# Expert lookup: the lower halves of the weighted column one-hots move from VectorE to GpSimd

## The chip, the cores and the metric

One core of one Trainium2 chip runs the whole program. The metric is the device time of one execution in microseconds (us); the time before is the median of three runs. Engines are named as in the profile: PE (TensorE matmul), PEld (its weight load), DVE (VectorE), ACT (ScalarE), POOL (GpSimd), SP (SyncE).

## The reference, cut to what matters

The program is a two-layer network on 4096 tokens of 256 features. The change lies in the last part, a product-key lookup of experts. For each token and each of 8 heads, the 16 best of 64 row keys and the 16 best of 64 column keys are combined to the best 16 of all pairs, and these 16 experts are read from two tables:

```python
sx, ix = jax.lax.top_k(sim[0], TOPK)
sy, iy = jax.lax.top_k(sim[1], TOPK)
all_scores = (sx[..., :, None] + sy[..., None, :]).reshape(B, N, HEADS, TOPK * TOPK)
all_indices = (ix[..., :, None] * NUM_KEYS + iy[..., None, :]).reshape(B, N, HEADS, TOPK * TOPK)
scores, pk = jax.lax.top_k(all_scores, TOPK)
indices = jnp.take_along_axis(all_indices, pk, axis=-1)
h = jnp.einsum('bnd,bnhkd->bnhk', xn, table_down[indices])
h = jax.nn.gelu(h, approximate=False) * jax.nn.softmax(scores, axis=-1)
out = jnp.einsum('bnhk,bnhkd->bnd', h, table_up[indices])
```

Only 4096 rows of each table can be reached, so the kernel does not gather: it multiplies each tile of 128 tokens with the whole down table, weighs the result with a matrix of softmax weights that is zero at experts not chosen, and multiplies that with the whole up table.

## The kernel before, in words

`lookup_experts` (from line 1467 on) handles 32 tiles of 128 tokens in a software pipeline: in step i the program finds the keys of tile i, spreads the choice of tile i-1 into one-hots, and finishes tile i-2. Steps 0 to 2 and the last four are written out, the ones between are a loop. Each engine has its own instruction queue, whose order is the order of the code; engines meet at semaphores (`Count` objects such as `c_tc`, waited for with `wait(engine, count, tile, k)`).

The matrix of weights for one tile is the product of two one-hots, summed by TensorE. An expert number is split into a row (0 to 127) and a column (0 to 31). `A` holds for each token and each of its 128 choices the one-hot of the row (f16). `B` holds the one-hot of the column times the softmax weight, as two f16 halves, upper (`B[:, 0]`) and lower (`B[:, 1]`), whose sum is the weight to more bits. TensorE's `pick` multiplies `A` with both halves of `B` into `ps_pick`.

VectorE's step i, in order: `find(i)` (lines 1770 to 1839: the top keys by MAX8, FIND_INDEX8 and MATCH_REPLACE8, the pairs, their decoding), into which `split(i-1)` (line 1767, `high`, read by TensorE to turn the choice) and the eight `apply` operations of tile i-2 (line 1847, `G` times `ps_pick`) are put; then `weigh(i)`; last `spread_out(i-1)` (lines 1849 to 1866). The latter has seven operations on 128x4096 f16 each: line 1855 the column one-hot into `B[:, 0]`, line 1858 that times the lower weights (`wlX`) into `B[:, 1]`, line 1859 that times the upper weights (`whX`) in place, and line 1861, four times, a quarter of the row one-hots `A`. The last of these raises `c_ab`, for which TensorE waits before `pick`.

TensorE's step i: the down matmuls of tile i-2 (line 1605), a first turn (1612, 1616), the rest of the turn after `high` (1620 to 1626), `pick` of tile i-2 in pieces (1593) with the key similarities of tile i+1 (1582) and a sum of offsets (1642) between them, then the up matmuls of tile i-2 (1656), which wait until all of `G` has been weighed. ScalarE makes the gelu (1683), widens the turned choice and weights into `rowX`, `colX`, `whX`, `wlX` (1698 to 1703, raising `c_tt` and `c_tc`), and the gate (1712).

GpSimd's step i has four small operations and a store: `s_t` times the gate (1724) and the sum into `x_t` (1726) for tile i-3, the differences of key numbers `rise` (1729), the store of the output (1733), and the scores less the best, `e` (1736), which waits for `c_top`. VectorE raises `c_top` right ahead of line 1826, its next operation.

Of the kernel before, what the change touches and what calls it, by code (L numbers as in the profile page):

```python
# [7 lines left out]
ALU = mybir.AluOpType  # L8
# [3 lines left out]
P = 128  # L12
# [1294 lines left out]
JJ = 32  # L1307
RL = 16
JL = 8
# [149 lines left out]
def lookup_experts(nc, mem, d, m):  # L1459
# [4 lines left out]
    t = Memory(nc, mem.sems)  # L1464
# [14 lines left out]
    whT, whX, wlX = t.sb("whT", [P, P], F16), t.sb("whX", [P, P, JL], F16), t.sb("wlX", [P, P, JL], F16)  # L1479
    A = t.sb("A", [P, P, P], F16)  # L1480
    B = t.sb("B", [P, 2, P, JJ], F16)
# [27 lines left out]
    c_tt = Count(mem, "rows_columns_widened", 1, 1)  # L1509
    c_tc = Count(mem, "choice_copied", 1, 1)  # L1510
    c_ab = Count(mem, "one_hots_made", 1)
    c_h = Count(mem, "down_summed", NH)
    c_g = Count(mem, "gelu_done", NH, 2)
    c_p = Count(mem, "weights_spread", NP)
# [12 lines left out]
    def wait(eng, c, i, k):  # L1527
        v = c.at(i, k)
        if not isinstance(v, int) or v > 0:
            eng.wait_ge(c.sem, v)  # L1530

    def stages(i, peeled):

        if not peeled:
            return True, True, True, True, True
        return i < NT, 1 <= i <= NT, 2 <= i <= NT + 1, i + 1 < NT, i >= 3

    def run(eng, step, first=0):

        for i in range(first, 3):  # L1540
            step(i, True)
        with eng.Fori(3, NT - 1) as i:
            step(i, False)
        for i in range(NT - 1, NT + 3):
            step(i, True)

    with nc.Block() as block:
        @block.sync
        def _(sp):
            def load_xs(i):  # L1550
                wait(sp, c_sims, i - 1, 1)
                sp.dma_start(xs[:, :, :], d["xgT"][:, :, bass.ds(i * P, P)]).then_inc(c_xs.sem, 16)

            def step(i, peeled):
                keys, spread, finish, ahead, close = stages(i, peeled)
                if finish:
                    wait(sp, c_h, i - 3, NH)
                    sp.dma_start(xh[:, :, :], d["xgT"][:, :, bass.ds((i - 2) * P, P)]).then_inc(c_xh.sem, 16)
                if ahead:
                    load_xs(i + 1)  # L1560
                if finish:
                    wait(sp, c_k, i - 2, 0)
                    sp.dma_start(x1[:, :], x1_t[:, bass.ds(i - 2, 1), :]).then_inc(c_rows.sem, 16)
                    sp.dma_start(s1[:, :], s1_t[:, bass.ds(i - 2, 1), :]).then_inc(c_rows.sem, 16)

            load_xs(0)
            run(sp, step)
            wait(sp, c_k, NT, 0)
# [148 lines left out]
        @block.gpsimd  # L1717
        def _(pool):
            def step(i, peeled):
                keys, spread, finish, ahead, close = stages(i, peeled)  # L1720
                if close:
                    wait(pool, c_oc, i - 3, 1)
                    wait(pool, c_rows, i - 3, 32)
                    nc.gpsimd.tensor_tensor(s1[:, :], s1[:, :], gate[:, :], ALU.mult).then_inc(c_fin.sem, 1)
                    wait(pool, c_fin, i - 3, 1)
                    nc.gpsimd.tensor_tensor(x1[:, :], x1[:, :], s1[:, :], ALU.add).then_inc(c_fin.sem, 1)
                if keys:
                    wait(pool, c_key, i, 1)
                    nc.gpsimd.tensor_tensor(rise[:, :, :, :], key[:, :, 1:, :], key[:, :, 0:TOP, :],
                                            ALU.subtract).then_inc(c_rise.sem, 1)  # L1730
                if close:
                    wait(pool, c_fin, i - 3, 2)
                    pool.dma_start(out_t[:, bass.ds(i - 3, 1), :], x1[:, :]).then_inc(c_k.sem, 16)
                if keys:
                    wait(pool, c_top, i, 1)
                    nc.gpsimd.tensor_tensor(e[:, :, :], best[:, :, :], best[:, :, 0:1].broadcast_to([P, PH, TOP]),
                                            ALU.subtract).then_inc(c_below.sem, 1)

            pool.wait_ge(zeroed, 1)
            run(pool, step)  # L1740

        @block.vector
        def _(vec):
            v = nc.vector
# [6 lines left out]
            ch = Chain(vec, chain)  # L1751
# [98 lines left out]
            def spread_out(i):  # L1850
                wait(vec, c_tc, i, 1)
                wait(vec, c_p, i - 1, NP)
                runs = lambda half: B[:, half, :, :].rearrange("p t (g j) -> p t g j", j=JL)
                over_runs = lambda w: w[:, :, :].unsqueeze(2).broadcast_to([P, P, JJ // JL, JL])
                ch.link(v.tensor_tensor(runs(0), over_runs(colX),
                                        m.iota[:, 0:JJ].rearrange("p (g j) -> p g j", j=JL).unsqueeze(1).broadcast_to(
                                            [P, P, JJ // JL, JL]), ALU.is_equal))
                ch.link(v.tensor_tensor(runs(1), runs(0), over_runs(wlX), ALU.mult))  # L1858
                v.tensor_tensor(runs(0), runs(0), over_runs(whX), ALU.mult)
                for k in range(0, P, P // 4):  # L1860
                    last = v.tensor_tensor(  # L1861
                        A[:, k:k + P // 4, :].rearrange("p t (g r) -> p t g r", r=RL),
                        rowX[:, k:k + P // 4, :].unsqueeze(2).broadcast_to([P, P // 4, P // RL, RL]),
                        m.iota[:, :].rearrange("p (g r) -> p g r", r=RL).unsqueeze(1).broadcast_to(
                            [P, P // 4, P // RL, RL]), ALU.is_equal)
                last.then_inc(c_ab.sem, 1)

            WEIGH, FIND, SPREAD = 2, 12, 2
            FILLED = 4

            def part(f, tile, base, links, *more):
# [5 lines left out]
            def step(i, peeled):  # L1877
                keys, spread, finish, ahead, close = stages(i, peeled)

                full = WEIGH + FIND + SPREAD  # L1880
                base = 0 if isinstance(i, int) and i == 0 else i * full - SPREAD
                fill = lambda g: apply(i - 2, g, g + 1) if finish else None
                split_before = lambda: split(i - 1) if spread else None
                if keys:
                    base = part(find, i, base, FIND, fill, split_before)
                    fill(FILLED)
                    base = part(weigh, i, base, WEIGH, fill)
                    fill(NP - 1)
                else:
                    split_before()  # L1890
                    for g in range(NP):
                        fill(g)
                if spread:
                    part(spread_out, i - 1, base, SPREAD)
# [5 lines left out]
def rest(nc, mem, sems, d, m):  # L1900
    a = Memory(nc, sems)

    arena = a.sb("arena", [P, 2, CC * N])
    m.xnT = arena[:, 0, :].rearrange("p (c n) -> p c n", c=CC)
    m.att = arena[:, 1, :].rearrange("p (t c) -> p t c", c=C)
    m.held = arena[:, 1, :].rearrange("p (t c) -> p t c", c=C)
    m.down = arena[:, 0, :].rearrange("p (c j r) -> p c j r", c=CC, j=JJ)
    m.up = arena[:, 1, :].rearrange("p (j c) -> p j c", j=JJ)
    m.down_load, m.up_load = (m.down[:, :, :, :], d["down"]), (m.up[:, :, :], d["up"])
    m.tables_in = mem.sem("tables_in")  # L1910
    layer1(nc, mem, sems, d, m)
    m.wk = a.sb("wk", [P, CC, 2 * PH * KEYS])
    m.first, m.rank = a.sb("first", [P, TOP, P], F16), a.sb("ranks", [P, TOP, P], F16)
    m.steps = a.sb("steps", [P, 2, TOP, P], F16)
    m.scaled = a.sb("scaled", [P, TOP + 2, P], F16)
    m.iota = a.sb("iota", [P, P], F16)
    l1_output(nc, mem, d, m)
    lookup_experts(nc, mem, d, m)
    a.ctx.close()
# [141 lines left out]
```

## Time and profile before

| | us |
|---|---|
| median of three runs | 4079.79 (4078.11 to 4089.42) |
| the profiled execution, its own time | 4083.82 |
| its span, first to last instruction | 4082.0 |
| PE busy in the span | 3677.6 |
| DVE busy | 3276.3 |
| ACT busy | 2205.8 |
| POOL busy | 190.6 |

The span is 1.8 us shorter than the execution's time. Busy time is an average over stages with different limits: the lookup is the last stage, from about 2440 us on, and what bounds it is read from its own stretch.

### The profile page before, as it was taken

How to read it: one execution, taken by the hardware profiler on the slowest of the kernel's cores; microseconds unless marked ns; L12 is line 12 of the kernel's file. 1: busy time of each engine (PE TensorE's matmuls, PEld its weight loads, DVE VectorE, ACT ScalarE, POOL GpSimd, SP SyncE). 2: the span in 40 equal slices, each digit the busy share in tenths (PEclk: the TensorE clock that was granted, in tenths of full speed). 3: DMA queues.
4: the chain of work that ended last, by engine and by line, in shares of the span. 5: the costliest groups of instructions: out<-in, count | busy, mean ns of one | idle time of the engine just before them, and what ended most of it. 6: DMA issues, size and time to landing. Idle time of an engine off the chain costs nothing. (4 is left out here: it accounts for less than half of the span.)

```text
span 4082.0 us, 91813 instructions
## 1 busy us (share of the span) xinstructions
PE 3677.6 (90%) x36043; PEld 2375.4 (58%) x36043; DVE 3276.3 (80%) x11000; ACT 2205.8 (54%) x2509; POOL 190.6 (5%) x278
## 2 busy tenths in 40 slices
PE   5899787999999999999999974999999999999989
PEld 4688653333333334333333354877787887777778
DVE  4165546888888888888888629999999999999994
ACT  2055522787878787878787823333443443443442
POOL 0311100000000000000000000000000000000000
PEclk8699986999999999999999987999999999999999
DMA  4599634101010101010100030000000000000000
GB/s 158 218 337 335 253 111 102 43 1 19 2 19 2 19 1 19 1 19 1 19 1 1 1 131 10 14 13 13 13 13 13 13 13 13 14 17 13 13 12 12
DMA packets 94471, 206.18 MB, mean 51 GB/s; under 512 B 19984, under 2 KB 66192, under 8 KB 81616
## 3 DMA queue, kind: packets, MB, share of 16 engines
q1 hardware_dynamic: 86720, 171.40, 13.6%
q0 software_dynamic: 7216, 22.96, 1.5%
q10 hardware_dynamic: 288, 8.39, 0.5%
q8 instruction: 172, 2.82, 0.3%
q14 instruction: 75, 0.61, 0.1%
HBM read 152.67 MB, written 50.03 MB: 50 GB/s over the span
## 5 line engine op out<-in xcount | busy, mean ns | idle before, releaser
L1111 DVE TENSOR_REDUCE mxc<-sq 128x1 f32<-128x512 f32 (+3 forms) x2304 | 1397.8, 642 | 239.0 <-PE sq L1166 141.5
L1033 ACT ACTIVATE pT<-st,abias_pair 128x1024 f32<-128x1024 f32 (+1 forms) x1152 | 1222.9, 1067 | 342.3 <-PE st L1184 199.7
L1166 PE MATMUL sq<-ka,qa 54*128 54x512 f16 (+3 forms) x2304 | 826.7, 377 | 26.2 <-DVE mxc L1111 19.1
L1184 PE MATMUL st<-qa,ka 54*128 54x512 f16 (+1 forms) x2304 | 784.3, 373 | 21.4 <-ACT pT L1033 20.5
L1211 PE MATMUL o<-pT,vpair 128*32 128x256 f32 x8704 | 697.4, 392 | 3.3 <-ACT o_sb L1049 2.8
L1184 PEld LDWEIGHTS st<-qa,ka 54*128 54x128 f16 x2304 | 202.7, 93 | 581.5 <-issue 449.5
L1656 PE MATMUL ps_up<-arena,G 128*128 128x256 f32 x2048 | 482.7, 399 | 25.1 <-DVE G L1847 25.1
L1605 PE MATMUL ps_down<-xh_t,arena 128*128 128x128 f32 x4096 | 471.9, 276 | 5.6 <-ACT G L1683 5.6
L1605 PEld LDWEIGHTS ps_down<-xh_t,arena 128*128 128x128 f32 x4096 | 466.0, 192 | 14.0 <-ACT G L1683 11.5
L1656 PEld LDWEIGHTS ps_up<-arena,G 128*128 128x128 f32 x2048 | 409.2, 201 | 89.0 <-DVE G L1847 28.4
L1712 ACT ACT_TABLE_LOAD x32 | 41.1, 1283 | 511.6 <-PE ps_up L1656 511.5
L1211 PEld LDWEIGHTS o<-pT,vpair 128*32 128x32 f32 x8704 | 172.5, 108 | 238.9 <-issue 224.0
L1166 PEld LDWEIGHTS sq<-ka,qa 54*128 54x128 f16 x2304 | 208.7, 93 | 167.7 <-DVE mxc L1111 124.4
L1593 PEld LDWEIGHTS ps_pick<-B,A 128*128 128x128 f16 x8192 | 220.1, 96 | 134.4 <-DVE G L1847 129.1
L1861 DVE TENSOR_TENSOR A<-rowX,iota 128x4096 f16<-128x4096 f16 x128 | 284.5, 2284 | 0.0
L1593 PE MATMUL ps_pick<-B,A 128*128 128x32 f16 x8192 | 236.5, 177 | 53.1 <-DVE G L1847 46.2
L1683 ACT ACTIVATE G<-ps_down 128x512 f32<-128x512 f32 x256 | 150.2, 597 | 243.7 <-PE ps_down L1605 243.2
L1847 DVE TENSOR_TENSOR G<-ps_pick,G 128x512 f32<-128x512 f32 x256 | 174.6, 682 | 26.6 <-PE ps_pick L1593 25.8
L517 PE MATMUL ps_h<-xe,w 128*128 128x128 f32 x1248 | 150.9, 280 | 36.6 <-DVE xe L552 36.3
L517 PEld LDWEIGHTS ps_h<-xe,w 128*128 128x128 f32 x1248 | 145.7, 195 | 48.7 <-DMA w<-in_w 43.8
L1189 PE MATMUL st<-below_masked,from_one 64*128 64x128 bf16 (+1 forms) x1024 | 152.0, 244 | 0.0
L1582 PE MATMUL ps_sims<-wk,xs_t 128*128 128x512 f32 x256 | 142.5, 664 | 10.4 <-DMA xs_t<-xgT 10.4
(264 smaller groups left out, 4387.7 us busy)
## 6 DMA issues: line engine op xcount, KB each, us to landing
w<-in_w SPq DMA_DIRECT2D x78, 1024.0 KB, 9.3
xs<-sorted_x SPq DMA_DIRECT2D x39, 258.0 KB, 10.8
sorted_x<-blank SPq DMA_DIRECT2D x4, 2064.0 KB, 15.3
kq<-halves SPq DMA_DIRECT2D x8, 1024.0 KB, 4.1
ka<-kq SPq DMA_DIRECT2D x48, 128.0 KB
qa<-kq SPq DMA_DIRECT2D x48, 128.0 KB
b<-in_b SPq DMA_DIRECT2D x39, 128.0 KB, 6.0
rows<-in_x SPq DMA_DIRECT2D x4, 1024.0 KB, 9.1
```

Source lines behind the costliest of these rows:

```text
L517: last = mm(ps_h[j % 2][:, f // 4, (f % 4) * P:(f % 4 + 1) * P], w1[j % B][:, c, f * P:(f + 1) * P], xe[j % 2][:, c, :], start=(c == 0), s ...
L1033: nc.scalar.activation(pT[s % 4][:, :, q0:], st[:, s % 2, :, q0:], ACT.Exp, bias=abias[u][:, hd, kt:kt + 1]).then_inc(c_exp.sem, 1)
L1111: nc.vector.tensor_reduce(mxc[b % 2][:, hd, a, k:k + 1], sq[:, n % 2, 0:w], AXX, ALU.max).then_inc(c_max.sem, 1)
L1166: last = mm(sq[:, n % 2, 0:w], m.qa[uu][used, q:q + P], m.ka[uu][used, k * QB:k * QB + w], start=True, stop=(k < b))
L1184: last = mm(st[:, s % 2, j, q0:], m.ka[u][used, kt * P:(kt + 1) * P], m.qa[u][used, b * QB + q0:(b + 1) * QB], start=True, stop=(r < 0))
L1189: last = mm(st[:, s % 2, j, q0:q0 + w], m.from_one[half, y, :], m.below_masked[half, y, QB - w:], start=False, stop=(y == 1))
L1211: last = mm(o4[r:r + 32, lo:hi], m.vpair[u][:, GK * g + j, hd, :], pT[(s + hd) % 4][:, j, lo:hi], start=(g == 0 and part == 0), stop=(g == ...
L1593: last = mm(ps_p[g % 2][:, j, :], A[:, k, :], B[:, half, k, :], start=(half == 0), stop=(half == 1))
L1605: last = mm(ps_h[g % 2][:, j, :], m.down[:, c, g * HB + j, :], xh[:, c, :], start=(c == 0), stop=(c == CC - 1))
L1656: last = mm(ps_o[:, 0:C], G[:, j, :], m.up[:, j, :], start=(j == 0), stop=(j == JJ - 1))
L1847: v.tensor_tensor(part, ps_p[g % 2][:, :, :].rearrange("p t j -> p j t"), part, ALU.mult).then_inc(c_w.sem, 1)
L1861: last = v.tensor_tensor(A[:, k:k + P // 4, :].rearrange("p t (g r) -> p t g r", r=RL), rowX[:, k:k + P // 4, :].unsqueeze(2).broadcast_to ...
```

## The change

GpSimd's step gets a fifth operation at its end: it waits for the widened weights of tile i-1 and for the column one-hot, and makes the lower half of `B` (128x4096 f16) from it. VectorE raises a new semaphore, `c_ones`, after the column one-hot, goes on with the four row operations, then waits for GpSimd's result (`c_low`) and makes the upper half in place, now as its last operation, which raises `c_ab`.

```diff
+    c_ones = Count(mem, "column_one_hots_made", 1)
+    c_low = Count(mem, "lower_columns_made", 1)
...
+                if spread:
+                    wait(pool, c_tc, i - 1, 1)
+                    wait(pool, c_ones, i - 1, 1)
+                    runs = lambda half: B[:, half, :, :].rearrange("p t (g j) -> p t g j", j=JL)
+                    nc.gpsimd.tensor_tensor(runs(1), runs(0),
+                                            wlX[:, :, :].unsqueeze(2).broadcast_to([P, P, JJ // JL, JL]),
+                                            ALU.mult).then_inc(c_low.sem, 1)
...
-                ch.link(v.tensor_tensor(runs(1), runs(0), over_runs(wlX), ALU.mult))
-                v.tensor_tensor(runs(0), runs(0), over_runs(whX), ALU.mult)
+                vec.sem_inc(c_ones.sem, 1)
                 for k in range(0, P, P // 4):
-                    last = v.tensor_tensor(
+                    v.tensor_tensor(
...
-                last.then_inc(c_ab.sem, 1)
-
-            WEIGH, FIND, SPREAD = 2, 12, 2
+                wait(vec, c_low, i, 1)
+                v.tensor_tensor(runs(0), runs(0), over_runs(whX), ALU.mult).then_inc(c_ab.sem, 1)
+
+            WEIGH, FIND, SPREAD = 2, 12, 1
```

## Rows read from the trace of the kernel before

**Rows 1.** The page: span and busy time of each engine.
```profile
span 4082.0 us, 91813 instructions
PE 3677.6 (90%) x36043; PEld 2375.4 (58%) x36043; DVE 3276.3 (80%) x11000; ACT 2205.8 (54%) x2509; POOL 190.6 (5%) x278
```

**Rows 2.** Busy time in a stretch of the lookup (start:end, length, engines, clock, DMA).
```profile
2600.00:3584.00 984.00, 898.27 (x10509) 783.57 (x10508) 948.71 (x4477) 397.77 (x420) 60.80 (x100) 0.98 0.04 13
```

**Rows 3.** Timeline of DVE around one spread (start, duration, engine, line, operation, idle before).
```profile
3205.07 2.12 DVE L1777 MAX8 val<-S 128x8 f32<-128x64 f32 x16
...
3220.45 0.29 DVE L1767 TENSOR_SCALAR high<-ps_turn 128x128 f16<-128x128 f32 x1
...
3238.41 2.28 DVE L1855 TENSOR_TENSOR B<-colX,iota 128x4096 f16<-128x4096 f16 x1
3240.72 2.29 DVE L1858 TENSOR_TENSOR B<-B,wlX 128x4096 f16<-128x4096 f16 x1
3243.05 2.29 DVE L1859 TENSOR_TENSOR B<-B,whX 128x4096 f16<-128x4096 f16 x1
3245.26 8.89 DVE L1861 TENSOR_TENSOR A<-rowX,iota 128x4096 f16<-128x4096 f16 x4
3254.07 2.12 DVE L1777 MAX8 val<-S 128x8 f32<-128x64 f32 x16
3256.34 0.09 DVE L1781 MATCH_VALUE_LOAD idx<-val,S 128x8 f32 x1 [0.15 <-DVE val L1777]
```

**Rows 4.** Line 1767, whole span: what it waited for (us in total, times).
```profile
  PE ps_turn L1612: 29.4, 15
```

**Rows 5.** Timeline of DVE at the end of the lookup.
```profile
4013.22 0.29 DVE L1767 TENSOR_SCALAR high<-ps_turn 128x128 f16<-128x128 f32 x1 [16.94 <-PE ps_turn L1612]
4055.14 1.42 DVE L1847 TENSOR_TENSOR G<-ps_pick,G 128x512 f32<-128x512 f32 x2 [15.86 <-PE ps_pick L1593]
```

**Rows 6.** Lines 1826, 1835 and 1736, whole span (duration ns min/median/max, starts).
```profile
L1826 DVE TENSOR_TENSOR past<-pos,first x32: 1468/1477/1478, 2462.0 to 3970.6; 128x2048 f16<-128x2048 f16 x32
L1835 DVE TENSOR_TENSOR past<-off,ranks x32: 1224/1225/1226, 2465.8 to 3974.4; 128x2048 f16<-128x2048 f16 x32
L1736 POOL TENSOR_TENSOR e<-best x32: 388/389/398, 2462.0 to 3970.6; 128x128 f32<-128x128 f32 x32
```

**Rows 7.** Timeline of all engines at one start of line 1826.
```profile
3228.81 1.48 DVE L1826 TENSOR_TENSOR past<-pos,first 128x2048 f16<-128x2048 f16 x1
3228.81 0.39 POOL L1736 TENSOR_TENSOR e<-best 128x128 f32<-128x128 f32 x1 [6.61 <-DVEq L1824]
```

**Rows 8.** Other operations of POOL, whole span (duration ns min/median/max, starts).
```profile
L1729 POOL TENSOR_TENSOR rise<-key x32: 614/615/617, 2454.9 to 3962.6; 128x256 f16<-128x256 f16 x32
L1724 POOL TENSOR_TENSOR s_t<-s_t,gate x32: 713/728/732, 2564.5 to 4076.5; 128x256 f32<-128x256 f32 x32
L106 POOL MEMSET eps<- x1: 98/98/98, 1.4 to 1.4; 128x1 f32 x1
```

**Rows 9.** Timeline of PE over one tile and the start of the next.
```profile
3238.54 15.77 PE L1656 MATMUL ps_up<-arena,G 128*128 128x256 f32 x64 [0.78 <-DVE G L1847]
3268.88 1.06 PE L1612 MATMUL ps_turn<-scaled,prod 128*128 128x128 f16 x16
3288.14 14.08 PE L1656 MATMUL ps_up<-arena,G 128*128 128x256 f32 x64 [0.78 <-DVE G L1847]
3316.79 1.06 PE L1612 MATMUL ps_turn<-scaled,prod 128*128 128x128 f16 x16
```

**Rows 10.** Timelines at the first tiles (PE, then DVE), and the stretch after PE's wait.
```profile
2529.34 0.29 PE L1620 MATMUL ps_turn<-high,scaled 128*128 128x128 f16 x1 [16.55 <-DVE high L1767]
2497.96 2.29 DVE L1855 TENSOR_TENSOR B<-colX,iota 128x4096 f16<-128x4096 f16 x1
2546.96 2.28 DVE L1855 TENSOR_TENSOR B<-colX,iota 128x4096 f16<-128x4096 f16 x1
2530.00:2547.00 17.00, 14.62 (x313) 11.78 (x311) 16.33 (x76) 12.00 (x9) 0.40 (x1) 0.90 0.04 10
```

**Rows 11.** Timeline of POOL: its first operation in the next step.
```profile
3256.27 0.73 POOL L1724 TENSOR_TENSOR s_t<-s_t,gate 128x256 f32<-128x256 f32 x1 [27.07 <-ACT gate L1712]
```

## The prediction, made before the change was run

> **What bounds the kernel now.** I read the page first: over the whole span PE is busy 90%, DVE 80% and POOL 5% [rows 1]. That is an average over stages, so I cut out the lookup, where the change lies. There DVE is busy 948.7 of 984 us, PE 898.3 and POOL 60.8 [rows 2]: DVE is the fuller engine, PE is close behind, and POOL is nearly empty. Next I read DVE's timeline from one spread to the next. From the first MAX8 of one step to that of the next it takes 3254.07 - 3205.07 = 49.0 us [rows 3], with no wait worth naming in between; so a tile takes at least the 49.0 us of DVE's own queue. The other bound is a loop through both engines. DVE works from `high` to the column one-hot, 3238.41 - 3220.45 = 18.0 us [rows 3]. Then PE runs from the start of the up matmuls to the end of the turn that `high` needs: 3269.94 - 3238.54 = 31.4 us in one tile and 3317.85 - 3288.14 = 29.7 us in the next [rows 9], the difference being up matmuls that took 15.77 and 14.08 us. With 0.1 us of handing over the loop needs 49.5 or 47.8 us. The two bounds thus lie within about a microsecond of each other, and change places from tile to tile. What DVE loses to the loop is seen at `high`: 29.4 us in 15 waits [rows 4], of which one of 16.94 us belongs to the drained end [rows 5]. That leaves 12.5 us in 14 waits.
>
> Not every spread counts. The last two of the 32 are followed by idle times of 16.94 and 15.86 us of DVE [rows 5], and hide several microseconds there. I count 30.
>
> **What is removed.** One DVE operation per tile, the lower product of line 1858. From its start to that of the next it takes 3243.05 - 3240.72 = 2.33 us [rows 3]. The upper product is only moved behind the row one-hots. It now starts after a wait for GpSimd; a wait of this kind at its shortest shows as 0.15 us on DVE, in the last row of [rows 3]. The new signal after the column one-hot costs nothing of its own: it takes the place of the link that held line 1858 back. `c_ab` still comes as the spread ends, and PE's `pick` lies behind the down matmuls and the turn, so it isn't what PE waits for.
>
> **What is added.** One GpSimd product of 128x4096 f16 per tile. The trace has none of this size, so I bound its duration T. The nearest in type is `rise`, 256 f16 elements in 615 ns [rows 8]. If all of it grows with the size, T is 16 x 615 = 9.84 us. If the 98 ns of a one-element GpSimd operation [rows 8] are fixed, T is (615 - 98) x 16 + 98 = 8.4 us, which I take. On the queue of POOL the product fits: it would start some 2.3 us after 3238.41 and end by about 3249.1, while the next operation there starts at 3256.27, when the gate is made [rows 11]. `rise`, the store and `e` lie behind that one. So nobody waits for POOL's queue, even with 7 us more.
>
> The four row one-hots meant to cover T take 8.89 us [rows 3]. On paper 8.4 fits under 8.9. The question is whether the two run beside each other.
>
> **What the trace shows of that.** Lines 1826 and 1835 are the same comparison on the same shape and types. Yet line 1835 takes 1225 ns and line 1826 1477 ns, in all 32 tiles within 10 ns [rows 6]. What differs is that GpSimd's `e` starts with line 1826 [rows 7]. Over 389 ns of GpSimd reading 128 elements of two inputs, a VectorE operation with two inputs loses 252 ns. Scaled by elements (32 times) GpSimd's product would hold VectorE's rows up by 8.06 us; scaled down once more by what f16 costs against f32 on GpSimd, 615 to 728 ns [rows 8], by 6.8 us. I take the middle, b = 7.4 us. Ends: 4.0 us, if f16 inputs are fetched two at a time (half of 8.06), and 9.84 us, if rows and product stand wholly one behind the other at the largest T. A b of nothing is against rows 6 and is left to a rival. A gain below nothing has no row that would carry it.
>
> The handing over is the same as at line 1826: `c_top` goes up and both engines start at once. It hardly matters who goes first. If the rows do, VectorE waits at their end for `c_low`, and the sum is the same.
>
> **The sum.** DVE per tile: b - 2.33 + 0.15 = 7.4 - 2.2 = +5.2 us. 30 tiles: +156 us. The 12.5 us that DVE now waits at `high` go away first, since PE is then always early: +143.5 us. PE gets some 5 us more of waiting per tile at `high`. Its granted clock might fall after that, but an early tile shows this to be harmless: PE waited 16.55 us, the clock was 0.90 of full speed in the following stretch, and DVE's period was still 2546.96 - 2497.96 = 49.0 us [rows 10]. From the profiled execution, 4083.8 us of its own time, this gives 4227. That execution lies 4.0 us above the median of the runs, so the forecast is **4223 us**, 3.5% slower.
>
> **A rule of the skill.** The rows say that GpSimd's operation took 252 of its 389 ns from VectorE. The Trainium skill, page "SBUF — State Buffer", section "Who interferes with whom", says that a VectorE instruction with two SBUF inputs and a GpSimd instruction that reads SBUF exclude each other, the later one blocked until the first has finished. By that rule b is all of T. For the size of T the page "GPSIMD Engine Reference", section "Performance versus the Vector engine", has 4497 ns for 2048 f32 elements, so an estimate of 9.0 us for 4096 and a total near 4270 us.
>
> **The rivals.**
> - *The whole product blocks* (the rule above). The mechanism from rows: b = T = 8.4 us, so 8.4 - 2.2 = +6.2 us per tile, +173 us net, 4253 us. For it: 128 elements are a short operation, whose fixed part may hide how much of a long one blocks. Against it: 137 of 389 ns cost nothing in rows 6. Chance 0.27.
> - *Half the traffic*: f16 inputs at half the cost, b = 4.0, +1.8 us per tile, 54 - 12.5 = +41 us, 4121 us. For it, 615 against 728 ns for twice the bytes shows that f16 is cheaper at all; against it, it isn't half [rows 8]. Chance 0.13.
> - *They run beside each other, so it is faster.* Rows 6 would then have another cause. DVE's queue falls to 46.8 us, and the loop through PE decides: 47.8 us where the up matmuls run in 14.08 us, no gain where they take longer. Of 30 tiles 13 or 14 are bound by the loop now; the other 17 gain 1.2 us: -20 us, 4060 us. It decides only if T stays under the 8.9 us of the rows; at 9.84 us VectorE waits for `c_low` and gains little. Chance 0.09.
> - *GpSimd needs more per element.* From 128 to 256 f32 elements its operations grow by 728 - 389 ns, 2.65 ns for each [rows 6, 8]; so 4096 take 10.9 us, all in VectorE's way: +8.7 us per tile, +249 us, 4329 us. For it: the weights come in runs of eight, again and again. Chance 0.07.
> - That the change does nothing isn't open: the operation leaves VectorE's queue and stands in POOL's.
>
> **How the numbers follow.** The forecast (a price of 6.8 to 8.1 us, 4205 to 4245) has 0.40; with 0.04 for what I haven't thought of, the cases make 1. The range runs from half the traffic (b = 4.0) to b = 9.84, +7.6 us per tile, +216 us: 4120 to 4300. It leaves out 0.20: running beside each other, the dearer elements and the unnamed. A measurement here can tell 0.3%, 12 us, from no change. Faster: 0.06, most of the rival that says so. Same: 0.05, its remainder with a late `c_low`, and part of the unnamed. Slower: 0.89.
>
> **What would show it right or wrong.** Right: the first row operation after the column one-hot lasts some 9 to 10 us rather than 2.28 (or a wait for `c_low` of that length stands ahead of the upper product); one MAX8 to the next is about 54 us; DVE's waits at `high` in the steady tiles vanish; PE's waits there grow to about 6 us a tile. The GpSimd product shows at 7 to 10 us. Wrong: row operations at 2.28 us while GpSimd works; a period under 49 us; or a POOL operation that still runs when the gate is made, so that `s_t` comes late.

## The result, and the profile after

The changed kernel takes 4243.31 us (median of 4 runs, 4238.73 to 4249.2) against 4084.61 us of the kernel before (4 runs, 4078.11 to 4095.44). The ratio is 1.0387, with a 95% interval of 1.0358 to 1.0416: 3.9% or 159 us slower. The forecast was 4223 us, 4120 to 4300.

The page of the changed kernel's profile, span and busy time of each engine, against [rows 1]; below them the groups of the rows (line 1869, formerly 1861) and of GpSimd's product:

```profile
span 4247.4 us, 91877 instructions
PE 3752.6 (88%) x36043; PEld 2451.9 (58%) x36043; DVE 3447.5 (81%) x10968; ACT 2212.8 (52%) x2509; POOL 564.8 (13%) x310
...
L1869 DVE TENSOR_TENSOR A<-rowX,iota 128x4096 f16<-128x4096 f16 x128 | 510.6, 4049 | 4.9 <-DVE B L1864 4.3
...
L1744 POOL TENSOR_TENSOR B<-B,wlX 128x4096 f16<-128x4096 f16 x32 | 298.8, 9338 | 380.7 <-DVEq L1867 380.7
```

VectorE issues 32 operations fewer and is busy 171 us longer. A busy engine that only stands is hidden in such a figure; the mean of 4049 ns for a row operation that took 2284 before gives it away. The timeline of DVE in one spread, to be laid beside [rows 3]:

```profile
3220.07 2.28 DVE L1864 TENSOR_TENSOR B<-colX,iota 128x4096 f16<-128x4096 f16 x1
3222.50 2.29 DVE L1869 TENSOR_TENSOR A<-rowX,iota 128x4096 f16<-128x4096 f16 x1 [0.15 <-DVE B L1864]
3224.71 9.33 DVE L1869 TENSOR_TENSOR A<-rowX,iota 128x4096 f16<-128x4096 f16 x1
...
3222.50 15.94 DVE L1869 TENSOR_TENSOR A<-rowX,iota 128x4096 f16<-128x4096 f16 x4 [0.15 <-DVE B L1864]
3238.37 2.81 DVE L1875 TENSOR_TENSOR B<-B,whX 128x4096 f16<-128x4096 f16 x1
3241.10 2.11 DVE L1786 MAX8 val<-S 128x8 f32<-128x64 f32 x16
```

The fourth line is the four row operations merged; the second and third are the first two of them, seen through narrow windows. And POOL's timeline over the same time:

```profile
3222.55 9.34 POOL L1744 TENSOR_TENSOR B<-B,wlX 128x4096 f16<-128x4096 f16 x1 [11.69 <-DVEq L1867]
3237.93 1.10 POOL L1726 TENSOR_TENSOR s_t<-s_t,gate 128x256 f32<-128x256 f32 x1 [6.04 <-ACT gate L1714]
3239.11 2.65 POOL L1728 TENSOR_TENSOR x_t<-x_t,s_t 128x256 f32<-128x256 f32 x1
```

The first row operation starts 0.05 us ahead of GpSimd's product and takes its usual 2.29 us. The second takes 9.33 us, 7.04 more than it needs, and ends about 2.2 us after the product does: it did nothing until the product was through. The other two are undisturbed. The four together take 15.94 us instead of 8.89, that is 7.05 us more.

The spread now takes 3241.10 - 3220.07 = 21.03 us, before it took 15.66. The 5.37 us more are: -2.33 for the product that left, +7.05 for the rows, +0.52 for the upper product (2.81 us instead of 2.29), +0.13 mostly for the start of the rows. A tile takes 54.61 us (the spread's first operation at 3220.07 and, one tile on, at 3274.68, which is where GpSimd's product, 3222.55 and 3277.16, puts it too), against 49.0.

Longest waits of DVE and of PE from 2600 to 4100 us (total, times, longest):

```profile
DVE G L1856 <- PE ps_pick L1595: 9.6, 56, 0.2
...
PE ps_turn L1622 <- DVE high L1776: 143.2, 28, 5.5
```

DVE no longer waits at `high` in these tiles. PE waits there instead, 5.1 us a tile, and it shows in the clock: 

```profile
3251.70:3256.80 5.10, 0.01 (x2) 0.01 (x1) 4.77 (x44) 1.59 (x2) 0.02 (x1) 0.76 0.00 0
3256.80:3261.00 4.20, 4.20 (x37) 4.14 (x38) 3.90 (x41) 3.58 (x1) 1.17 (x2) 0.50 0.15 44
3261.00:3266.00 5.00, 5.00 (x104) 3.62 (x103) 4.67 (x28) 4.73 (x6) 0.39 (x1) 0.98 0.21 68
```

These are stretches of one tile (start:end, length, busy time of PE, PEld, DVE, ACT, POOL, then the granted clock). PE does nothing for 5.1 us, then turns the choice at a granted clock of 0.50, the lower of its two levels (1.2 GHz), and is back near 2.4 GHz for `pick`. `pick` comes about 2 us later after `high` than before, so the first weighing of `G` waits a little: 9.6 us in all, against 4.6 us (28 waits) over as many tiles before.

### The profile page after: what moved, and what is told of

The parts are those of the page before. It is cut to its first block and busy times, and to the rows that moved or that the text cites. A ratio compares the mean times of both kernels' runs of the same rounds, so it can differ in the third digit from the quotient of the medians.

```text
span 4247.4 us, 91877 instructions
## 1 busy us (share of the span) xinstructions
PE 3752.6 (88%) x36043; PEld 2451.9 (58%) x36043; DVE 3447.5 (81%) x10968; ACT 2212.8 (52%) x2509; POOL 564.8 (13%) x310
## 5 line engine op out<-in xcount | busy, mean ns | idle before, releaser
L1184 PE MATMUL st<-qa,ka 54*128 54x512 f16 (+1 forms) x2304 | 788.1, 378 | 18.9 <-ACT pT L1033 18.1
L1211 PE MATMUL o<-pT,vpair 128*32 128x256 f32 x8704 | 708.2, 397 | 3.3 <-ACT o_sb L1049 2.8
L1658 PE MATMUL ps_up<-arena,G 128*128 128x256 f32 x2048 | 500.7, 410 | 25.1 <-DVE G L1856 25.1
L1869 DVE TENSOR_TENSOR A<-rowX,iota 128x4096 f16<-128x4096 f16 x128 | 510.6, 4049 | 4.9 <-DVE B L1864 4.3
L1658 PEld LDWEIGHTS ps_up<-arena,G 128*128 128x128 f32 x2048 | 423.0, 208 | 93.2 <-DVE G L1856 28.4
L1744 POOL TENSOR_TENSOR B<-B,wlX 128x4096 f16<-128x4096 f16 x32 | 298.8, 9338 | 380.7 <-DVEq L1867 380.7
L1016 POOL COPY vpair<-vall 128x1088 f32<-128x1088 f32 x8 | 9.2, 1148 | 1430.8 <-PE o L1211 1305.3
L1622 PE MATMUL ps_turn<-high,scaled 128*128 128x128 f16 x64 | 19.1, 298 | 184.6 <-DVE high L1776 184.6
```

The lines of the kernel that those rows point to most:

```text
L1184: last = mm(st[:, s % 2, j, q0:], m.ka[u][used, kt * P:(kt + 1) * P], m.qa[u][used, b * QB + q0:(b + 1) * QB], start=True, stop=(r < 0))
L1211: last = mm(o4[r:r + 32, lo:hi], m.vpair[u][:, GK * g + j, hd, :], pT[(s + hd) % 4][:, j, lo:hi], start=(g == 0 and part == 0), stop=(g == ...
L1658: last = mm(ps_o[:, 0:C], G[:, j, :], m.up[:, j, :], start=(j == 0), stop=(j == JJ - 1))
L1744: nc.gpsimd.tensor_tensor(runs(1), runs(0), wlX[:, :, :].unsqueeze(2).broadcast_to([P, P, JJ // JL, JL]), ALU.mult).then_inc(c_low.sem, 1)
L1869: v.tensor_tensor(A[:, k:k + P // 4, :].rearrange("p t (g r) -> p t g r", r=RL), rowX[:, k:k + P // 4, :].unsqueeze(2).broadcast_to([P, P ...
```

## The experiments

**The product behind the rows.** GpSimd starts when the rows are made, beside VectorE's search; a separate tile for the column one-hot lets VectorE make the upper product at once. The diff is against the changed kernel; the upper product behind the rows goes, and TensorE, ScalarE and VectorE get waits for `c_low`, which are not shown.

```diff
+    ones = t.sb("column_ones", [P, P, JJ], F16)
...
-                    wait(pool, c_ones, i - 1, 1)
+                    wait(pool, c_ab, i - 1, 1)
...
-                    nc.gpsimd.tensor_tensor(runs(1), runs(0),
+                    nc.gpsimd.tensor_tensor(runs(B[:, 1, :, :]), runs(ones[:, :, :]),
...
+                v.tensor_tensor(runs(B[:, 0, :, :]), runs(ones[:, :, :]), over_runs(whX), ALU.mult)
                 for k in range(0, P, P // 4):
```

> GpSimd's lower product waits until the row one-hots are made, so that it runs beside the next step's MAX8, FIND_INDEX8 and MATCH_REPLACE8, which read one tile each; the column one-hot gets a tile of its own, so that VectorE makes the upper product at once. Lock theory (a two-input VectorE operation and a reading GpSimd operation exclude each other, whole operations): the rows take 8.9 us again, the product 7.0 to 7.3 us (the 9.34 us of the changed kernel less the 2.28 us of the first row operation, for which it stood blocked), the search operations keep their 0.2 us, VectorE's queue falls from 49.0 to about 46.7 us a tile, and the loop through TensorE (47.8 to 50.9 us) decides: 5 to 25 us faster than the kernel before. Sharing theory (both engines take turns at the reads, and any VectorE operation that reads the tile memory pays): the product still takes about 9.3 us and the search stretches by several microseconds a tile: 50 to 54 us a tile, 30 to 130 us slower than before.

Measured: 4037.88 us (median of 4 runs) against 4084.26 of the kernel before, a ratio of 0.9893 (0.9877 to 0.9910): 46 us faster than before, more than either theory had said. POOL's timeline, then DVE's:

```profile
3228.96 7.25 POOL L1746 TENSOR_TENSOR B<-column_ones,wlX 128x4096 f16<-128x4096 f16 x1 [22.80 <-DVE A L1872]
...
3219.93 8.89 DVE L1872 TENSOR_TENSOR A<-rowX,iota 128x4096 f16<-128x4096 f16 x4
3228.73 2.12 DVE L1788 MAX8 val<-S 128x8 f32<-128x64 f32 x16
3237.46 2.12 DVE L1798 MAX8 val<-S 128x8 f32<-128x64 f32 x16 [0.15 <-DVE S L1793]
```

And the row operations over the whole span (duration ns min/median/max, starts), none of which stands any more:

```profile
L1872 DVE TENSOR_TENSOR A<-rowX,iota x128: 2283/2285/2289, 2500.8 to 3989.6; 128x4096 f16<-128x4096 f16 x128
```

The same GpSimd product takes 7.25 us here. From the first MAX8 to the second group it is 3237.46 - 3228.73 = 8.73 us, as in the changed kernel, where only the last 0.66 us of `x_t` ran beside them (3249.81 - 3241.10 = 8.71). So the search (MAX8, FIND_INDEX8, MATCH_REPLACE8, which go through one tile at a time) isn't held up, and doesn't hold the product up. A tile takes 47.9 us (the next product starts at 3276.89).

**GpSimd first.** The changed kernel with four one-element memsets on VectorE between the signal and the rows.

```diff
                 vec.sem_inc(c_ones.sem, 1)
+                for k in range(4):
+                    v.memset(spare[:, k:k + 1], 0.0)
```

> As the changed kernel, but VectorE makes four one-element memsets between its signal and the first row operation, so that GpSimd starts first. Lock theory: the product takes about 7.0 us instead of 9.34, the first row operation 9 us or a little more, the other three 2.28, and the spread is as long as in the changed kernel but for the memsets (21 to 21.5 us): order doesn't matter. Sharing theory: the product keeps its 9.3 us.

Measured: 4238.79 us (one run), inside the range of the changed kernel (4238.73 to 4249.2). DVE, then POOL:

```profile
3212.50 9.31 DVE L1872 TENSOR_TENSOR A<-rowX,iota 128x4096 f16<-128x4096 f16 x1
3221.74 6.68 DVE L1872 TENSOR_TENSOR A<-rowX,iota 128x4096 f16<-128x4096 f16 x3
...
3212.43 7.24 POOL L1745 TENSOR_TENSOR B<-B,wlX 128x4096 f16<-128x4096 f16 x1 [11.69 <-DVEq L1868]
```

Now the product starts 0.07 us ahead, takes 7.24 us, and it is the first row operation that stands. The rows end 15.9 us after their start, as before. Order decides who waits, not how long both take together. It also tells how to read the 9.34 us in the changed kernel: 7.24 of work and the time for which it stood behind a row operation. Taking turns is ruled out, since neither engine slows the other while it has the reads.

**Writes alone.** The changed kernel, but GpSimd sets the lower halves to zero, so the lower parts of the weights are left out.

```diff
-                    nc.gpsimd.tensor_tensor(runs(1), runs(0),
-                                            wlX[:, :, :].unsqueeze(2).broadcast_to([P, P, JJ // JL, JL]),
-                                            ALU.mult).then_inc(c_low.sem, 1)
+                    nc.gpsimd.tensor_tensor(spare[:, :], wlX[:, 0, 0:2], wlX[:, 1, 0:2], ALU.mult)
+                    nc.gpsimd.memset(B[:, 1, :, :], 0.0).then_inc(c_low.sem, 1)
```

> GpSimd only sets the lower halves to zero (a memset of 128x4096 f16 behind a product of two elements that takes the wait); the lower parts of the weights are left out. 
Measured: 4051.02 us (one run), 33 us under the kernel before, somewhat more than expected. POOL, then DVE:

```profile
3223.39 2.30 POOL L1744 TENSOR_TENSOR spare<-wlX 128x2 f16<-128x2 f16 x1 [11.71 <-DVEq L1866]
3225.63 3.50 POOL L1745 MEMSET B<- 128x4096 f16 x1
...
3223.34 8.90 DVE L1868 TENSOR_TENSOR A<-rowX,iota 128x4096 f16<-128x4096 f16 x4 [0.15 <-DVE B L1863]
```

A memset of the same 4096 elements runs for 3.50 us beside the rows, and they take their 8.90 us. The product of two elements ahead of it takes 2.30 us: it reads, and stands until the first row operation is through. It is GpSimd's reads, not its writes, that exclude these operations.

**Half of the product.** The changed kernel, but VectorE makes the lower halves of 64 choices ahead of its rows, GpSimd the other 64.

```diff
-                    runs = lambda half: B[:, half, :, :].rearrange("p t (g j) -> p t g j", j=JL)
+                    runs = lambda half: B[:, half, 0:P // 2, :].rearrange("p t (g j) -> p t g j", j=JL)
...
                 vec.sem_inc(c_ones.sem, 1)
+                rest = lambda half: B[:, half, P // 2:, :].rearrange("p t (g j) -> p t g j", j=JL)
+                ch.link(v.tensor_tensor(rest(1), rest(0), wlX[:, P // 2:, :].unsqueeze(2).broadcast_to(
+                    [P, P // 2, JJ // JL, JL]), ALU.mult))
```

> GpSimd makes the lower halves of 64 of 128 choices, VectorE the others ahead of its rows. Lock theory with a price per element: GpSimd's own time is about 3.6 us, one row operation takes about 5.9 us (2.28 and 3.6), the spread 18 to 18.6 us, a tile 51.5 to 52.2 us, some 75 to 90 us over the kernel before. If the price were mostly fixed: the row operation stays at about 9 us and the spread at 21 to 22 us.

Measured: 4147.96 us (one run), 64 us over the kernel before, 11 us under the least that was expected. POOL, then DVE:

```profile
3225.22 4.74 POOL L1744 TENSOR_TENSOR B<-B,wlX 128x2048 f16<-128x2048 f16 x1 [11.69 <-DVEq L1867]
...
3226.44 5.68 DVE L1872 TENSOR_TENSOR A<-rowX,iota 128x4096 f16<-128x4096 f16 x1
3226.44 12.29 DVE L1872 TENSOR_TENSOR A<-rowX,iota 128x4096 f16<-128x4096 f16 x4
3238.64 2.28 DVE L1878 TENSOR_TENSOR B<-B,whX 128x4096 f16<-128x4096 f16 x1
```

GpSimd's 4.74 us hold about 1.2 us for which it stands behind VectorE's half (1.23 us). The rows lose 12.29 - 8.89 = 3.40 us for 2048 elements, 7.05 for 4096: the price goes by the element, about 1.7 ns each. The spread is 18.1 us (3240.85 - 3222.74). The upper product takes 2.28 us here (the median of its 32), not 2.81; in this tile `s_t` starts 1.70 us after it. A tile takes 51.43 us (to the next column one-hot at 3274.17), just under what was expected; 30 times 2.43 less the 12.5 is 60 us.

**The order alone.** The kernel before, in which VectorE makes everything; only the upper product is put behind the rows.

```diff
-                v.tensor_tensor(runs(0), runs(0), over_runs(whX), ALU.mult)
...
-                last.then_inc(c_ab.sem, 1)
+                v.tensor_tensor(runs(0), runs(0), over_runs(whX), ALU.mult).then_inc(c_ab.sem, 1)
```

> Only the order of the change: VectorE makes column one-hot, lower product, rows, and the upper product last; GpSimd has no part. If the whole loss comes from GpSimd's reads, the spread is 15.7 us and a tile 49.0 us where VectorE decides, as in the kernel before: within 0.3% of it. If the order had a price of its own (the upper product last, the signal to TensorE with it), the spread or TensorE's waits grow and it is 5 us or more slower.

Measured: 4086.43 us (10 runs) against 4083.85, a ratio of 1.0004 (0.9985 to 1.0022). The spread takes 15.65 us (3256.64 - 3240.99). The order costs nothing that can be told; the loss is GpSimd's part.

**The gate later.** What makes the upper product 0.52 us longer? GpSimd's product with the gate waits until it is made.

```diff
                     wait(pool, c_rows, i - 3, 32)
+                    if not (isinstance(i, int) and i - 2 >= NT):
+                        wait(pool, c_ab, i - 2, 1)
```

> The changed kernel, but GpSimd's product with the gate waits until VectorE has made the upper product. In the changed kernel the upper product takes 2.81 us instead of 2.29 and the gate's product starts 0.44 us ahead of its start. Lock theory: with the gate's product moved behind, the upper product takes 2.29 us again, the sum into x takes 0.73 us instead of 2.65, a tile 54.1 us instead of 54.6, and the total is some 15 us under the changed kernel's. If the 0.5 us has another cause (the in-place operation after the rows, the wait): it stays at 2.81 us.

Measured: 4227.94 us (one run), 15 us under the changed kernel's median and 11 us under the lowest of its runs. DVE, then POOL:

```profile
3226.67 2.28 DVE L1877 TENSOR_TENSOR B<-B,whX 128x4096 f16<-128x4096 f16 x1
...
3229.10 0.73 POOL L1728 TENSOR_TENSOR s_t<-s_t,gate 128x256 f32<-128x256 f32 x1 [8.90 <-DVE B L1877]
3229.91 0.73 POOL L1730 TENSOR_TENSOR x_t<-x_t,s_t 128x256 f32<-128x256 f32 x1
```

The 0.52 us are gone, and so are the stretched `s_t` and `x_t` (1.10 and 2.65 us in the changed kernel). A tile takes 54.15 us instead of 54.61, which in 30 tiles makes 14 us. It was the same exclusion once more, between two other operations that the longer spread had pushed into each other.

**Both products behind the rows.** As the first experiment, against which the diff stands, with the upper product on GpSimd too.

```diff
+                    nc.gpsimd.tensor_tensor(runs(B[:, 0, :, :]), runs(ones[:, :, :]),
+                                            whX[:, :, :].unsqueeze(2).broadcast_to([P, P, JJ // JL, JL]), ALU.mult)
...
-                v.tensor_tensor(runs(B[:, 0, :, :]), runs(ones[:, :, :]), over_runs(whX), ALU.mult)
```

> As the kernel with the lower product behind the rows, but GpSimd makes the upper products there as well, and VectorE only the one-hots. GpSimd is then busy 14.5 us behind the rows, and ends some 4 to 6 us ahead of the pick that needs both. VectorE's queue falls by 2.3 us more, to 44.4 us a tile. If the loop through TensorE decides, as thought, the tile stays at 47.9 us, VectorE's waits at high grow to 3.5 to 4 us a tile, and the total lies within 10 us of the kernel with the lower product alone behind the rows (4038 us). If VectorE still decided: 45.6 us a tile and some 60 us less. If GpSimd's products now meet the pairs' additions, which read two tiles: those stretch, and it is slower than with one product.

Measured: 4042.71 us (4 runs), a ratio of 0.9895 (0.9863 to 0.9927) to the kernel before: the same as with one product. The timeline of POOL's second product, then of the pairs' additions on DVE:

```profile
3239.93 7.25 POOL L1748 TENSOR_TENSOR B<-column_ones,wlX 128x4096 f16<-128x4096 f16 x1
...
3246.85 2.26 DVE L1809 TENSOR_TENSOR cand<-val 128x128 f32<-128x128 f32 x7
```

DVE's waits at `high` from 2600 to 3960 us (total, times, longest):

```profile
DVE high L1780 <- PE ps_turn L1614: 65.2, 28, 3.9
```

The pairs' additions, two inputs each, take 2.26 us together instead of 0.99, as the second product ends only at 3247.18, and `s_t` follows it. That is free here, since VectorE waits 2.3 us a tile at `high` anyhow (less than the 3.5 to 4 expected, the additions having taken the rest; with one product 39.0 us in 28 waits, 1.4 each). The tile stays at 47.9 us: the loop through TensorE decides, and VectorE is no longer the bound.

## Why the prediction came out as it did

*The place and the sign* were right: GpSimd's product and the rows don't run beside each other, VectorE's queue grows, and the growth goes straight to the end. 252 ns in one row of the trace before [rows 6] were enough to see it.

*The price b* was put at 7.4 us and measured 7.05. That it came so close is luck: the way to it was wrong, and two errors met. The stretch of line 1826 was read as a share, 252 of 389 ns, and T as 8.4 us. In fact nearly the whole product blocks: where it came first it took 7.24 us, and the row operation lost 7.03. Of the 0.21 us between them 0.07 are the product's head start; the 0.14 left are the 137 ns of [rows 6], a fixed part of an operation, which does not grow with its length. And T is 7.24 us, shorter than both 8.4 and the 9.84 of the upper bound. From 615 ns for 256 elements to 7.24 us for 4096 it is 1.73 ns for each element, so by this line about 0.17 us of `rise` are fixed, where the 98 ns of a memset were taken. So the rival "the whole product blocks" had the mechanism, and mis-sized T: with 7.05 in place of 8.4 its sum is b - 2.2 = 4.85 us a tile, 146 - 12.5 = 133 us. The two terms below make up the rest.

The Trainium skill, page "SBUF — State Buffer", section "Who interferes with whom", states that exclusion for VectorE instructions with two SBUF inputs against GpSimd instructions that read SBUF, and not for ones that only write it. The runs agree in each part: 9.33 us against 2.29 for two inputs, 3.50 us of memset at no cost, MAX8 undisturbed. Its companion figure (page "GPSIMD Engine Reference", section "Performance versus the Vector engine") of 4497 ns for 2048 f32 elements gave 9.0 us; for f16 the measured 7.24 us decides.

*Missed: the upper product and the gate.* The prediction looked at POOL's queue and saw that the new product would be through before `s_t` starts at 3256.27 [rows 11]. It did not ask what would lie beside `s_t` on VectorE once the spread was 5 us longer. That is the upper product, and it costs 0.52 us a tile, some 15 us in 30 tiles.

*Missed in part: the clock.* The tile in [rows 10] with PE's long wait kept its 49.0 us, and from it the prediction took the clock's fall as harmless. It is nearly so: outside the spread a tile is 0.24 us longer (5.61 - 5.37), and DVE's waits for `pick`, which rose from 4.6 to 9.6 us in 28 tiles, are 0.18 us of that. That it is the turn at half clock that delays `pick` fits the rows, but no run took the clock away.

*The sum.* 5.61 us a tile where 5.2 was forecast; 30 tiles make 168, less the 12.5 us of waits at `high`, which did vanish: 156 us, where 143.5 was forecast and 159 is the difference of the medians. In the two profiled executions the spans differ by 165.4 us, but 12.5 of these lie ahead of the lookup (the first column one-hot starts at 2510.5 instead of 2498.0), in code that is the same; from there to the end it is 152.9.

*A sign that failed:* the row operation that lasts 9 to 10 us was to be the first. It is the second, since VectorE started 0.05 us ahead. That nothing depends on it was said, and the run with GpSimd first shows it.

*The rival that ended faster* was sized at 20 us. With the products out of each other's way the kernel gains 46 us, and 33 with the memset. The step that failed is the count of 17 tiles with a gain of 1.2 us: it took the long up matmuls (15.5 to 17.1 us) of the other 13 as given. With the product behind the rows they take 14.09 us in 28 of 32 tiles. The long ones start at the lower clock. These are the first 3 us of up matmuls (start:end, length, busy time of PE, PEld, DVE, ACT, POOL, then the granted clock): a long and a short one in the kernel before, one in the changed kernel, one with the product behind the rows.

```profile
3238.54:3241.54 3.00, 3.00 (x7) 2.38 (x8) 2.96 (x2) 0.00 (x0) 0.00 (x0) 0.53 0.00 0
3288.14:3291.14 3.00, 3.00 (x14) 2.66 (x15) 2.97 (x2) 0.00 (x0) 0.00 (x0) 1.00 0.00 0
...
3220.21:3223.21 3.00, 3.00 (x7) 2.47 (x8) 2.85 (x2) 0.00 (x0) 0.66 (x1) 0.50 0.00 0
...
3215.54:3218.54 3.00, 3.00 (x14) 2.67 (x15) 2.96 (x2) 0.00 (x0) 0.00 (x0) 1.00 0.00 0
```

How many are long goes with PE's waits at `high`: 30 of 32 in the changed kernel, where PE waits 5.1 us a tile, 16 before (26.3 us in 28 tiles, 0.9 each), 4 with the product behind the rows (9.7 us, 0.3 each). No run changed these waits alone, so that they are the reason is not shown.

## What to carry to other kernels

In this kernel work that reads two tiles, moved from VectorE to GpSimd, went aside only where the operations beside it didn't read two tiles too, so choose the place by the inputs of what runs there and not by which engine is idle: the same product cost 159 us beside the row one-hots and gained 46 us beside the search. Of operations with one input only those of the search were tried. Look in the trace for two equal operations with unequal times, and at what starts together with the longer one. And when a stretch grows, ask which pairs of operations it newly brings together.

## What the runs showed of the hardware that had not been expected

A GpSimd operation's time in the profile includes the time for which it is blocked: 9.34 us with 7.24 of work, 2.30 us for a product of two elements, 2.65 us for a sum that takes 0.73. And MAX8 and FIND_INDEX8 beside a GpSimd product of 7.25 us took 214 and 218 ns, where they take 211 and 220 in the kernel before.
